# Attention and mixture-of-experts block: normalised rows stored as two half precision parts, and a tile's gathered rows turned by a DMA transposition

**Profiler page.** One profiled execution on the slowest core, in us unless ns is written; L12 is line 12 of the kernel. 1 busy time (PEld: TensorE's weight loads), 2 busy tenths in 40 slices (PEclk: granted clock), 3 DMA queues, 4 the chain that ended last, 5 costly groups with the idle time before them and its releaser, 6 DMA issues.

```text
span 704.6 us, 9391 instructions
## 1 busy us (share of the span) xinstructions
PE 562.4 (80%) x2669; PEld 306.2 (43%) x2670; DVE 338.1 (48%) x782; ACT 223.6 (32%) x423; POOL 271.3 (39%) x375
## 2 busy tenths in 40 slices
PE   6000189939996599939897989999999999999990
PEld 2000154424442344414444545656565656566550
DVE  1782747735594757838579742222323222222220
ACT  3650036594362035421464022121221212121210
POOL 2263723253502734237054042444444444444331
PEclk9655589969999599977898999999999999999996
DMA  8300098003200040000505035443534444444422
GB/s 286 118 0 0 21 396 314 0 0 118 78 0 0 1 173 7 1 0 0 202 0 165 0 127 136 76 79 70 88 65 86 65 84 71 78 74 74 74 34 42
DMA packets 31115, 56.45 MB, mean 80 GB/s; under 512 B 2280, under 2 KB 12776, under 8 KB 31088
## 3 DMA queue, kind: packets, MB, share of 16 engines
q0 software_dynamic: 8736, 20.45, 16.8%
q1 hardware_dynamic: 20768, 34.89, 14.1%
q10 hardware_dynamic: 1584, 0.79, 0.4%
HBM read 37.24 MB, written 18.87 MB: 80 GB/s over the span
## 4 chain that ended last, share of the span: by engine, by line
PE 58%; DVE 13%; issue 13%; POOL 7%; ACT 4%; DMA 3%; POOLq 0%; SPq 0%; ACTq 0%; DVEq 0%
PE ps L1225 20%; PE ps L1242 14%; PE ps L1163 8%; PE ps L1152 4%; DVE junk L718 3%; POOL room L393 3%; PE ps L1175 2%; PE ps L1117 2%; PE ps L1123 2%; POOL room L399 2%; PE ps L1234 2%; PE ps L1109 1%; ACT room L538 1%; DMA out<-room,ridx 1%; DVE arena L856 1%
## 5 line engine op out<-in xcount | busy, mean ns | idle before, releaser
L1225 PE MATMUL ps<-w_sb,room 128*128 x936 | 146.0, 312 | 2.7 <-DVE room L993 2.7
L1152 PE MATMUL ps<-arena 128*128 128x512 f16 (+1 forms) x576 | 128.4, 385 | 0.0
L1225 PEld LDWEIGHTS ps<-w_sb,room 128*128 128x128 f16 x936 | 91.2, 98 | 68.7 <-issue 24.6
L1242 PE MATMUL ps<-arena,room 128*128 (+1 forms) x234 | 106.8, 593 | 0.0
L1163 PE MATMUL ps<-sw_sb,arena 128*128 128x512 f32 x192 | 96.5, 649 | 0.0
L638 ACT ACTIVATE room<-ps,scl 128x352 f32<-128x352 f32 x39 | 21.6, 554 | 212.6 <-PE ps L1225 212.6
L1152 PEld LDWEIGHTS ps<-arena 128*128 128x128 f16 (+1 forms) x576 | 57.8, 101 | 70.3 <-issue 7.2
L489 POOL DMA_INDIRECT out<-room,ridx x39 | 62.5, 1603 | 63.6 <-DVE room L1076 62.8
L1123 PE MATMUL ps<-ident,room 128*128 128x128 f32 x64 | 14.3, 416 | 90.5 <-DVE room L798 90.5
L1067 DVE SCALAR_TENSOR_TENSOR room<-ps,scl,room 128x352 f32<-128x352 f32 x39 | 22.8, 584 | 132.4 <-ACT room L638 132.4
L476 POOL DMA_INDIRECT room<-z_rows,gidx x39 | 40.8, 1046 | 60.1 <-PE ps L1175 57.6
(11 more groups left out here) (191 smaller groups left out, 713.6 us busy)
## 6 DMA issues: line engine op xcount, KB each, us to landing
w_sb<-in_L_ffn_w SPq DMA_DIRECT2D x16, 704.0 KB, 7.7
arena<-in_x SPq DMA_DIRECT2D x4, 1024.0 KB, 8.9
z_rows<-room SPq DMA_DIRECT2D x4, 1024.0 KB, 4.3
out<-arena SPq DMA_DIRECT2D x4, 1024.0 KB, 5.3
arena<-in_L_ffn_w SPq DMA_DIRECT2D x8, 512.0 KB, 5.1
w_sb<-in_L_ffn_sw SPq DMA_DIRECT2D x2, 1408.0 KB, 8.8
arena<-in_L_ffn_w SPq DMA_DIRECT2D x8, 192.0 KB, 5.4
sw_sb<-in_L_ffn_sw SPq DMA_DIRECT2D x1, 1280.0 KB, 15.8
```

What stands on the lines that cost most here:

```text
L1152: ins = pe.matmul(bank(HG0 + 2 * (c % 2) + a)[0:m], sw13_v[:, a, k, hw, c * P:c * P + m], zT[b % 2][:, hz, k, :], start=(k == 0 and hw == ...
L1225: ins = pe.matmul(bank(EH + 2 * par + a)[:, 0:FI], zgT[par][:, hz, k, :], w13_v[:, bass.ds(e + E * a, 1), k, hw, :].rearrange("p a i -> p ...
L1242: ins = pe.matmul(bank(EY + par), hgT[par][0:m, c, :], w2_v[0:m, bass.ds(e, 1), c, :].rearrange("p a n -> p (a n)"), start=(c == 0), stop= ...
```

**Timings so far.**

| | before |
|---|---|
| time, median of 3 runs | 703.06 us (700.06 to 704.56) |
| span of the profiled execution | 704.6 us |
| TensorE busy | 562.4 us (80%) |
| VectorE, ScalarE, GpSimd busy | 338.1, 223.6, 271.3 us |
| upward matmuls of the tiles, L1225 | 146.0 us, 936 of 312 ns |
| downward matmuls, L1242 | 106.8 us, 234 of 593 ns |
| gathers, L476, GpSimd | 40.8 us, 39 of 1046 ns |
| accumulating stores, L489, GpSimd | 62.5 us, 39 of 1603 ns |
| a 128x512 GpSimd tensor_tensor, L393 | 1268 ns |
| a 128x512 GpSimd tensor_scalar, L434 | 768 ns median |
| the last three accumulating stores, issued at | 684.50, 690.67 and 696.39 us |
| landing of the four 1 MB stores to z_rows, median | 4.3 us |
| loop over tiles | 415.4 us to the end, some 6.9 us a tile |
| granted TensorE clock, 433 to 676 us | 1.00 |

**Reference program.**

```python
# x (4, 512, 512), ctx (4, 512, 128)
def xattn(h, adj, Wq, Wk, gamma_raw):          # adj = layernorm(x), 512 x 512 per batch
    sim = einsum('bhnd,bhmd->bnm', Q, K) / (sqrt(32) * 4)
    threshold = top_k(sim, 153)[0][:, :, -1:]
    A = sigmoid(sim) * (sim >= threshold)
    A = (A + swapaxes(A, -1, -2)) * 0.5
    return (1 - g) * adj + g * A               # g = sigmoid(gamma_raw)

def ffn(z, ...):                               # z = layernorm(x), 2048 tokens of 512
    topk_w, topk_idx = top_k(softmax(z @ gate_w.T), 2)    # 8 experts, 2 per token, renormalised
    y_e = (silu(z @ w1[e]) * (z @ w3[e])) @ w2[e]         # inner width 352
    shared = silu(z @ sw1) * (z @ sw3) @ sw2              # inner width 704
    return sum over the two experts (topk_w * y_e) + shared

x = x + xattn(ctx, layernorm(x), Wq, Wk, gamma_raw)
x = x + ffn(layernorm(x), gate_w, w1, w3, w2, sw1, sw3, sw2)
```

**Change tried.** The rows z are no longer stored as float32. ScalarE writes the high half precision part of each 128x512 tile and GpSimd the low part (z minus high) into `zhl`, which lies where S lies; SyncE stores `zhl`, of the same size in bytes. The next batch's similarities, which go to S, therefore wait for the store (`z_out`) and not for the mask. In the tile loop the gather brings rows of two half precision parts (2 KB, as before), and one `dma_start_transpose`, issued by ScalarE two tiles ahead, writes them turned into `zgT`. TensorE's transposes of the rows, ScalarE's cast, VectorE's subtraction and the PSUM bank EZ's use are gone.

```diff
--- before.py
+++ after.py
@@ -111,13 +111,15 @@
         S = in_room(0, NT * N).rearrange("p (t n) -> p t n", t=NT)
         A = in_room(NT * N, NT * N).rearrange("p (t n) -> p t n", t=NT)
         z = A
+        zhl = in_room(0, NT * N).bitcast(F16).rearrange("p (t h n) -> p t h n", t=NT, h=2)
         c_in = in_room(2 * NT * N, NT * DC).rearrange("p (t d) -> p t d", t=NT)
         cT = in_room(2 * NT * N + N, N)
         qT = in_room(2 * NT * N, N)
         kT = in_room(2 * NT * N + 2 * N, N)
 
-        zg = [in_room(i * DM, DM) for i in range(2)]
-        zgT = [in_room((2 + i) * DM, DM).bitcast(F16).rearrange("p (h k n) -> p h k n", h=2, k=KC) for i in range(2)]
+        zg = [in_room(i * DM, DM).bitcast(F16) for i in range(2)]
+        zgT_in = [in_room((2 + i) * DM, DM).bitcast(F16).rearrange("p (c n) -> p c n", n=P) for i in range(2)]
+        zgT = [v.rearrange("p (h k) n -> p h k n", h=2) for v in zgT_in]
         ysb = [in_room((4 + i) * DM, DM) for i in range(2)]
         esil = [in_room(6 * DM + i * FI, FI) for i in range(2)]
         ehg = [in_room(6 * DM + (2 + i) * FI, FI) for i in range(2)]
@@ -209,7 +211,7 @@
 
         INV_T = 2
         HG0 = 4
-        EZ, EH, EHT, EY = 0, 1, 5, 6
+        EH, EHT, EY = 1, 5, 6
 
 
         ACT_TILES = {True: 2, False: 2}
@@ -292,8 +294,9 @@
                     sp.wait_ge(sm(f"w13_in{g % 4}"), 16 * (g // 4))
                 sp.dma_start(w13_in[:, g + 1], src.rearrange("(k p) i -> p k i", p=P)).then_inc(sm(f"w13_in{g % 4}"), 16)
             for b in range(B):
-                sp.wait_ge(sm("z_done"), NT * (b + 1))
-                sp.dma_start(z_dram[b * N:(b + 1) * N].rearrange("(t p) n -> p t n", p=P), z).then_inc(sm("z_out"), 16)
+                sp.wait_ge(sm("zhl_low"), NT * (b + 1))
+                sp.dma_start(z_dram[b * N:(b + 1) * N].rearrange("(t p) n -> p t n", p=P),
+                             zhl.rearrange("p t h n -> p t (h n)")).then_inc(sm("z_out"), 16)
                 if b >= 1:
                     store_res(sp, b - 1)
                     if b + 1 < B:
@@ -439,6 +442,12 @@
                 gp.partition_all_reduce(missed[:, 1:2], missed[:, 0:1], P, RMAX).then_inc(sm("missed_any"), 1)
 
 
+            def low_rows(b):
+
+                for t in range(NT):
+                    gp.wait_ge(sm("zhl_high"), NT * b + t + 1)
+                    gp.tensor_tensor(zhl[:, t, 1, :], z[:, t, :], zhl[:, t, 0, :], ALU.subtract).then_inc(sm("zhl_low"), 1)
+
             for b in range(B + 1):
                 if b == 2:
                     norm(1)
@@ -458,6 +467,7 @@
                         sigmoid(b)
                         add_a(b)
                         normed(b)
+                        low_rows(b)
 
             gp.wait_ge(sm("z_out"), 16 * B)
             gp.wait_ge(sm("tokid_made"), 1)
@@ -469,7 +479,7 @@
                     gp.sem_inc(sm("pool_pass"), 1)
                 gp.tensor_copy(gidx[par][:], tokid[:, bass.ds(j, 1)]).then_inc(sm("gidx_made"), 1)
                 if not first:
-                    gp.wait_ge(sm("zg_turned"), j - 1)
+                    gp.wait_ge(sm(f"zgT_in{par}"), landed(j - 2, par))
                     gp.sem_inc(sm("pool_pass"), 1)
                 gp.wait_ge(sm("gidx_made"), j + 1)
                 gp.sem_inc(sm("pool_pass"), 1)
@@ -533,7 +543,7 @@
                 for t in range(NT):
                     act.wait_ge(sm("sim_made"), NT * b + t + 1)
                     if b:
-                        act.wait_ge(sm("masked"), NT * b)
+                        act.wait_ge(sm("z_out"), 16 * b)
                     act.wait_ge(sm("standard_set"), b + 1)
                     act.activation(S[:, t, :], bank((t + 3) % 4), ACT.Identity, scale=sc3[:, 0, t:t + 1],
                                    bias=sc3[:, 1, t:t + 1]).then_inc(sm("sim_done"), 1)
@@ -559,6 +569,12 @@
                     if b >= 2:
                         act.wait_ge(sm("s_up"), SC * (b - 1))
                     act.copy(zT[b % 2][:, 0, k, :], bank(k)).then_inc(sm("zT_high"), 1)
+
+            def high_rows(b):
+                for t in range(NT):
+                    act.wait_ge(sm("z_done"), NT * b + t + 1)
+                    act.wait_ge(sm("masked"), NT * (b + 1))
+                    act.copy(zhl[:, t, 0, :], z[:, t, :]).then_inc(sm("zhl_high"), 1)
 
             def square_shared():
                 act.wait_ge(sm("sw13_in"), 32)
@@ -608,6 +624,7 @@
                 count(0, i)
             high_shared()
             tanh(0)
+            high_rows(0)
             turn_z(0)
             for b in range(B):
                 if b + 1 < B:
@@ -630,6 +647,7 @@
                     for g in split_at(b, s):
                         high_expert(g)
                 if b + 1 < B:
+                    high_rows(b + 1)
                     turn_z(b + 1)
 
 
@@ -637,9 +655,10 @@
                 act.wait_ge(sm("e_up"), j + 1)
                 act.activation(esil[par], bank(EH + 2 * par)[:, 0:FI], ACT.Silu, scale=scl[:, 1, 1:2]).then_inc(sm("e_silu"), 1)
 
-            def zg_ev(j, par):
-                act.wait_ge(sm("zg_turned"), j + 1)
-                act.copy(zgT[par][:, 0], bank(EZ).rearrange("p (k n) -> p k n", k=KC)).then_inc(sm("zgT_high"), 1)
+            def turn_rows(j, par):
+                act.wait_ge(sm(f"gathered{par}"), landed(j, par))
+                act.sem_inc(sm("act_pass"), 1)
+                act.dma_start_transpose(zgT_in[par], zg[par]).then_inc(sm(f"zgT_in{par}"), 16)
 
             def hgT_ev(j, par):
                 act.wait_ge(sm("e_hturned"), j + 1)
@@ -653,16 +672,15 @@
                     if not isinstance(s, int) or s >= 2:
                         act.wait_ge(sm("e_hg"), s - 1)
                     silu_e(s, par)
-                if not isinstance(s, int) or s + 1 < ET:
-                    if not isinstance(s, int) or s >= 1:
-                        act.wait_ge(sm("e_up"), s)
-                    zg_ev(s + 1, 1 - par)
+                if not isinstance(s, int) or s + 2 < ET:
+                    turn_rows(s + 2, par)
                 if not isinstance(s, int) or 1 <= s <= ET:
                     if not isinstance(s, int) or s >= 3:
                         act.wait_ge(sm("e_down"), s - 2)
                     hgT_ev(s - 1, 1 - par)
 
-            zg_ev(0, 0)
+            turn_rows(0, 0)
+            turn_rows(1, 1)
             for s in range(5):
                 e_step(s, s % 2)
             with act.Fori(5, ET - 2, 2) as s:
@@ -987,11 +1005,6 @@
                 link(dve.tensor_scalar(place[:, 1, 0:1], tok1[:, 0:1], float(TT * P), None, ALU.add))
                 link(dve.tensor_scalar(place[:, 0, :], placed[:, 0, :], 0.0, place[:, 1, 0:1], ALU.is_equal, ALU.mult))
                 dve.scalar_tensor_tensor(rowid[:], placed[:, 0, :], -1.0, place[:, 0, :], ALU.add, ALU.add).then_inc(sm("rowid_made"), 1)
-
-            def low_row(j, par):
-                dve.wait_ge(sm("zgT_high"), j + 1)
-                dve.tensor_tensor(zgT[par][:, 1], bank(EZ).rearrange("p (k n) -> p k n", k=KC), zgT[par][:, 0],
-                                  ALU.subtract).then_inc(sm("zgT_done"), 1)
 
             sim_stats(0)
             stats1(0)
@@ -1023,8 +1036,6 @@
                     else:
                         if b == B - 1 and s == 7:
                             place_pairs()
-                        if b == B - 1 and s == STEPS - 1:
-                            low_row(0, 0)
                         add_y(b, s - SC)
                     if b + 1 < B:
                         for i in halving_range(s):
@@ -1066,8 +1077,6 @@
                     dve.wait_ge(sm("e_silu"), s + 1)
                     dve.scalar_tensor_tensor(ehg[par], bank(EH + 2 * par + 1)[:, 0:FI], scl[:, 1, 1:2], esil[par],
                                              ALU.mult, ALU.mult).then_inc(sm("e_hg"), 1)
-                if reg or s + 1 < ET:
-                    low_row(s + 1, 1 - par)
                 if reg or s >= 2:
                     if reg or s >= 4:
                         dve.wait_ge(sm("y_out"), 16 * (s - 3))
@@ -1168,12 +1177,6 @@
             def invert(c):
                 pe.wait_ge(sm("inv_made"), 2 * c + 2)
                 pe.matmul(bank(INV_T)[:, 0:2 * ET], qoh[:, c % INV_BUFS], joh[:, c % INV_BUFS].rearrange("p a j -> p (a j)"), start=(c == 0), stop=(c == SLOTS * TT - 1)).then_inc(sm("inv_used"), 1)
-
-            def turn_rows(j, par):
-                pe.wait_ge(sm(f"gathered{par}"), landed(j, par))
-                for k in range(KC):
-                    ins = pe.transpose(bank(EZ)[:, k * P:(k + 1) * P], zg[par][:, k * P:(k + 1) * P], ident[:])
-                ins.then_inc(sm("zg_turned"), 1)
 
             project(0)
             similar(0)
@@ -1207,8 +1210,6 @@
                             invert(c)
                             if c == SLOTS * TT - 1:
                                 pe.sem_inc(sm("attn_idle"), 1)
-                        if s == STEPS - 2:
-                            turn_rows(0, 0)
                 if b + 1 < B:
```

(6 more changed lines are left out.)

**After the run.** The changed kernel took 719.73 us (median of 4 runs, 716.49 to 720.97), the kernel before 703.09 us. The profiled execution of the changed kernel spans 717.4 us, against 704.6; so the two profiles show 12.8 of the 16.6 us by which the medians differ. Further down, a range "in the runs compared" leaves out executions more than 1.5% above the fastest of the same kernel: of ten each, 705.3 and 707.2 us for the changed loop alone and 717.0 us for the padded kernel, none of them profiled, so that their cause is open.

A forecast was written before the change was run, and what follows sets the result against it. The prediction took TensorE to bound the mixture-of-experts loop and a serial chain of waits the attention part. It summed 703.1 - 15.5 + 2 + 13.3 + 3 to 706 us, range 694 to 745.

The forecast's parts named there:

- the step on the loop: Mixture-of-experts loop: without the four transposes TensorE saves 0.43 us a tile, over some 36 tiles 15.5 us.
- the 8.5 us that it has: Tile loop: time from silu's end to the tile's need; the DMA transposition, estimated at 4 to 7 us, should hide.
- a danger on the slow side: Tile loop: a transposition that slows the accumulating stores holds up every tile; one more microsecond per tile gives 745 us.
- The similarities wait for the store, 13.3 us: Attention, batch 1: similarities start only when batch 0's rows are stored, at 121.4 instead of 108.11, 13.3 us later.
- The case that the prediction named on the fast side: Attention, batch 0's store wait: other ScalarE and VectorE work absorbs part, leaving 5 us; the time is about 696 us.
- The later batches, 3 us for GpSimd's four subtractions: Attention, batches 1 and 2: four subtractions delay the store and next x load, 5.1 us each, less slack: plus 3 us.
- The loop's start, 2 us for the exposed transposition: Start of the tile loop: the transposition stands exposed behind ScalarE's last weight work, estimated at plus 2 us.
- 16.3 were forecast: Ahead of the loop: 13.3 us for batch 1's wait for the store and 3 us for the later batches.

The follow-up runs named there:

- the changed loop alone: The changed kernel with its attention half as before (no high and low parts of z, similarities wait for the mask, two store waits added): 694.93 us, ratio 0.9859.
- the padded kernel: The changed kernel with 48 semaphore increments more in GpSimd's program, where GpSimd idles ahead of the gathers: 706.88 us, ratio 1.0058.
- the new attention half alone: The kernel before with high and low parts written and stored and similarities waiting for the store; in the loop only the gather's type differs: 716.75 us, ratio 1.0187.

**Why the range held and the step on the loop failed.**

**The main cause.** The tile loop fell into a bad phase; the phase is the offset between the DMA issues of two engines in a step. In the changed kernel ScalarE issues each DMA transposition 0.2 us after GpSimd's accumulating store (medians); the transposition's packets go first, the store's begin 2.7 us after its issue instead of 2.2, and it is seen landed after 5.8 us instead of 5.1. GpSimd's serial chain of stores then takes 6.8 us a tile, and that, no longer TensorE's 6.49 us, sets the pace. One added wait for TensorE, which let the chain catch up once, moved the transposition to 1.9 us after the store and brought the steps to 6.49 us and the kernel from 719.7 to 711.8 us. Forty-eight increments added to GpSimd's program where it idles, which put the first store on time, brought it to 706.9 us with all the work of the change still done. So the phase is worth about 13 us (ratio to the kernel before 1.0241 against 1.0058; from the first downward matmuls on 270.0 against 257.4 us), most of the 16.6 us that the change lost. The wait of batch 1's similarities for the store of batch 0's rows, ahead of the loop, costs about as much, and was forecast; the loop's gain would have paid for it.

**TensorE's four transposes leave the path and the loop is 15.5 us shorter: this step failed, with 3.5 us measured.** The steps without them are 6.49 us, as the prediction's 0.43 us less than 6.92 says, wherever TensorE sets the pace: with the changed loop alone and the attention as before, the kernel took 694.9 us (ratio 0.986), and the part from the first downward matmuls on 258.5 instead of 273.5 us. In the full change that part took 270.0. The prediction asked whether the transposition fits in the 8.5 us that it has, and it does (4.5 us to landing). It did not price what the transposition does to the chain that came next: at the loop's end, where the stores no longer wait for TensorE, they stood 6.2 us apart in the kernel before, so only 0.3 us lay between them and TensorE's new 6.49, and a landing 0.7 us later used that up. It named this as a danger on the slow side and left it out of the sum.

**Why it does not heal.** ScalarE's transposition waits for a gather that stands in GpSimd's queue behind a store. Where GpSimd is late, gather and transposition are late with it, the transposition meets the next store, and GpSimd stays late. With an eighth of the transposition the same bad start healed in seven steps, since the chain then needed 6.1 us. With the whole one it needs 6.8 and TensorE runs ahead until it is held up.

**What set the phase.** In the changed kernel the first accumulating store went out 3.2 us after its data instead of 1.0. In the gap the trace has an instruction load, a packet on queue q14, and GpSimd waits for nothing else that it shows. With the 48 increments added there is a packet on q14 where GpSimd idles, at 398.3 us, instead, and the gap is gone. That the lateness leads to the bad phase is shown by the padded kernel and by the added wait, one of which removes it and the other makes up for it. That the load makes the store late rests on the padding, which changed nothing else, and on all eight traces: the five with a q14 packet between the first store's data and its issue have it late by 2 us or more, the three without have it on time. The Trainium skill, "Runtime: NRT & Kernel Launch", section "Instruction fetch mechanics", says that the sequencer fetches an engine's program in blocks through a DMA queue of its own, and that crossing from one block to the next is mostly hidden. The packet in the gap agrees with the first; the 2.2 us, and the phase that they set, were not hidden.

**The similarities wait for the store, 13.3 us: right, somewhat too large.** Batch 1's similarities started 10.8 us later, since the store was issued at 109.5 instead of 111.3 and landed in 9.3 instead of 10.1 us. The wait came through to the end: with batch 0's rows stored ahead of the last six weight loads the wait was 2.0 us and the kernel took 708.5 us, some 11 less. The case that the prediction named on the fast side, in which VectorE and ScalarE mix in other work and absorb most of the wait, did not come.

**The later batches, 3 us for GpSimd's four subtractions: in sum about right.** Batch 2's transposes of the masked result lost 3.8 us more and batch 3's gained 0.7. Before the first gather 3.0 us came back in the changed kernel, and 4.5 us with the new attention half alone; why stays open. That half alone, with the old loop, took 716.8 us (ratio 1.0187, 13 us), with a spread from 712 to 719 that no run here explains.

**The loop's start, 2 us for the exposed transposition: too small.** The changed kernel lost 6.7 us between the first upward and the first downward matmuls (22.5 us instead of 15.8). The transposition of tile 2 took 10.65 us to land among the loads of the last downward weights, and TensorE's granted clock was 0.77 on the mean, where the kernel before had 1.00. With one eighth of each transposition moved this stretch took 16.0 us, at a clock of 1.00.

The forecast of 706 us is what the change costs without the bad phase: the two halves measured alone multiply to 706 us, and the padded kernel took 706.9. That is partly luck, for in the padded kernel two terms miss in opposite directions: up to the first upward matmuls it lost 10.9 us where 16.3 were forecast, and at the loop's start 6.1 us where it was 2, while the loop from the first downward matmuls on gave 16.0 back, as forecast. The range held the 719.7 us only because it allowed for a slower chain of stores, at a microsecond a tile; 0.3 us a step came.

**What to carry to other kernels.**

When work leaves the engine that sets the pace, measure the next chain in the same step, here from one store's issue to the next, and count the margin between the two; a new DMA that can meet that chain has to be priced by what it does to its landings, not only by its own. Where two engines wait for each other's DMAs across steps, the loop can have more than one stable phase: take the offset between the two issues from the timeline, and nudge it, by a single wait or by idle instructions that shift the program, before the change is judged. Before data is moved into a buffer that is reused, look where the transfer that frees it stands in its queue.

**What the runs showed that was not expected.**

- A DMA transposition of 128 x 1024 half precision numbers from SBUF to SBUF lands in 4.5 us at the median, 3.1 us where nothing else moved until its packets were through (the one issued at 453.96), and 10.65 us among weight loads. ScalarE's queue shows its issue as 1.25 us.
- The same loop, with the same instructions, ran at 6.8 or at 6.5 us a step according to 2.2 us at its first store.
- Semaphore increments that nothing waits for, 48 of them in GpSimd's program, made the changed kernel 1.8% faster.
